# Edge gathers on two semaphores, with GpSimd's wait for a landing moved half a round later and passed to DVE by a third

## What was changed

The gathers signal one of two semaphores, by the parity of their round. GpSimd no longer waits for round r-1 before it issues round r: it issues four gathers of round r, waits for all eight of round r-1, and adds one to a third semaphore, then issues the other four. After the last round it waits once more and signals. The join on DVE waits for that third semaphore. The wait for the join of four rounds ago stays where it was.

```diff
-        s_rows = ph.sem("rows")
+        s_rows = [ph.sem(f"rows{i}") for i in range(2)]
+        s_landed = ph.sem("landed")
...
+            def landed(r):
+                pool.wait_ge(s_rows[r % 2], (r // 2 + 1) * (16 * GT))
+                pool.sem_inc(s_landed, 1)
+
             for r in range(ROUNDS):
-                if r:
-                    pool.wait_ge(s_rows, r * (16 * GT))
                 if r >= AHEAD:
                     pool.wait_ge(s_joined, r - AHEAD + 1)
                 for i in range(GT):
+                    if r and i == GT // 2:
+                        landed(r - 1)
                     t = SORTED + r * GT + i
                     pool.indirect_dma_start(rows[:, r % AHEAD, i, :], None, dr.table,
                                             bass.IndirectOffsetOnAxis(ap=g.src_idx[:, t:t + 1], axis=0)
-                                            ).then_inc(s_rows, 16)
+                                            ).then_inc(s_rows[r % 2], 16)
+            landed(ROUNDS - 1)
...
                 v.wait_ge(s_pre[GATHERED], r + 2)
-                v.wait_ge(s_rows, r * (16 * GT) + 16 * GT)
+                v.wait_ge(s_landed, r + 1)
```

## What the kernel has to compute

```python
m_in = jnp.concatenate([h[src], h[dst], edge_attr], axis=1)
msg = jax.nn.relu(m_in @ msg_w1 + msg_b1) @ msg_w2 + msg_b2
agg = jax.ops.segment_sum(msg, dst, num_segments=h.shape[0])
upd_in = jnp.concatenate([h, agg], axis=1)
upd = jax.nn.relu(upd_in @ upd_w1 + upd_b1) @ upd_w2 + upd_b2
return h + upd
```

## Baseline

| what | value |
|---|---|
| median of 3 runs | 3514.72 us (3503.59 to 3514.77) |
| the profiled execution: time, span | 3515.34 us, 3513.6 us |
| TensorE (PE) busy | 3152.2 us, 90% |
| VectorE (DVE) busy | 1664.7 us, 47% |
| ScalarE (ACT) busy | 1253.5 us, 36% |
| GpSimd (POOL) busy | 894.2 us, 25% |
| granted TensorE clock, mean | 0.963 |

### One profiled run, no edit

One profiled execution on the slowest core, in us unless ns is written; L12 is line 12 of the kernel. 1 busy time (PEld: TensorE's weight loads), 2 busy tenths in 40 slices (PEclk: granted clock), 3 DMA queues, 4 the chain that ended last, 5 costly groups with the idle time before them and its releaser, 6 DMA issues. The chain is left out here.

```text
span 3513.6 us, 84735 instructions
## 1 busy us (share of the span) xinstructions
PE 3152.2 (90%) x24546; PEld 2455.8 (70%) x24547; DVE 1664.7 (47%) x4537; ACT 1253.5 (36%) x3809; POOL 894.2 (25%) x938
## 2 busy tenths in 40 slices
PE   5988999998989989999789999999996788888888
PEld 3656666666774444444469999999885788777777
DVE  7977778888974430000444211111234454444444
ACT  6766777777760230000343222211233111111111
POOL 2000000000020000000057777300123656666651
PEclk8999999999999999999689999999997899999999
DMA  3012222333339468979134432322342444434342
GB/s 86 18 38 72 72 72 77 105 109 112 125 115 236 120 145 212 215 181 227 30 74 126 109 78 77 82 72 72 96 116 68 104 104 97 98 91 94 92 98 79
DMA packets 115781, 368.35 MB, mean 105 GB/s; under 512 B 37613, under 2 KB 54481, under 8 KB 102712
## 3 DMA queue, kind: packets, MB, share of 16 engines
q1 hardware_dynamic: 86647, 334.12, 34.5%
q0 software_dynamic: 25696, 29.21, 5.8%
q10 hardware_dynamic: 3154, 1.60, 0.2%
HBM read 278.22 MB, written 86.61 MB: 104 GB/s over the span
## 5 line engine op out<-in xcount | busy, mean ns | idle before, releaser
L2647 POOL DMA_INDIRECT edge_rows<-src_table,src_idx x432 | 458.6, 1062 | 292.7 <-DMA edge_rows<-src_table,src_idx 165.1
L2295 POOL DMA_INDIRECT slots<-lane,src_idx x352 | 342.1, 972 | 107.6 <-issue 107.6
L1422 PE MATMUL prop_ps<-rows,y 125*128 125x500 f32 (+1 forms) x798 | 305.5, 542 | 14.8 <-DMA rows<-adj_rows 8.0
L2837 PE MATMUL edge_ps<-edge_work 128*128 128x125 f32 x2128 | 284.1, 290 | 36.4 <-DVE m_agg_t L2696 36.4
L781 ACT ACTIVATE build_place<-build_place,w 128x128 f32<-128x128 bf16 x690 | 264.9, 402 | 142.2 <-DVE build_place L725 102.0
L851 PE MATMUL build_ps<-build_place 128*128 128x325 bf16 (+1 forms) x1380 | 298.3, 298 | 1.4 <-ACT build_place L781 0.4
L2837 PEld LDWEIGHTS edge_ps<-edge_work 128*128 128x128 f32 x2128 | 264.7, 202 | 44.0 <-issue 40.0
L843 PE MATMUL build_ps<-build_place 128*128 128x325 bf16 (+1 forms) x690 | 207.1, 300 | 66.7 <-DVE build_place L727 30.8
L1422 PEld LDWEIGHTS prop_ps<-rows,y 125*128 125x128 f32 x798 | 143.4, 191 | 174.6 <-issue 153.0
L725 DVE TENSOR_SCALAR build_place<-key_id,lane,one_w 128x128 f32<-128x128 f16 x690 | 237.5, 344 | 57.4 <-issue 28.6
L2818 PE MATMUL edge_ps<-m_store,edge_hot_t 125*128 x3192 | 220.0, 227 | 45.0 <-DVE edge_hot_t L2723 44.8
(11 more groups left out here) (466 smaller groups left out, 6266.2 us busy)
## 6 DMA issues: line engine op xcount, KB each, us to landing
rows<-adj_rows SPq DMA_DIRECT2D x62, 1367.2 KB
cnt_panels<-build_cnt SPq DMA_DIRECT2D x50, 683.6 KB
adj_rows<-rows SPq DMA_DIRECT2D x25, 1367.2 KB
n<-cnt_panels SPq DMA_DIRECT2D x40, 683.6 KB
orders_panel<-cnt_panels SPq DMA_DIRECT2D x40, 683.6 KB
edge_src_row<-slot_lanes SPq DMA_DIRECT2D x60, 250.0 KB
edge_dst_row<-slot_dst SPq DMA_DIRECT2D x60, 250.0 KB
h<-cnt_panels SPq DMA_DIRECT2D x20, 683.6 KB
```

The costliest lines, as they stand in the source:

```text
L1422: last = pe.matmul(ps[:, c, 0:n * B], (y[0:B] if h else g.h)[:, row, 0:D], rows[slot][:, b0 * B:(b0 + n) * B], start=at == 0, stop=at == N ...
L2295: pool.indirect_dma_start(dr.slots, bass.IndirectOffsetOnAxis(ap=g.src_idx[:, j:j + 1], axis=0), g.pay[:, j, :], None).then_inc(s_scattere ...
L2647: pool.indirect_dma_start(rows[:, r % AHEAD, i, :], None, dr.table, bass.IndirectOffsetOnAxis(ap=g.src_idx[:, t:t + 1], axis=0)).then_inc( ...
L2837: last = pe.matmul(bank, act[s][:, i, :], hot[s][:, i * B:(i + 1) * B], start=i == 0, stop=i == GT - 1)
```

## Forecast, written ahead of the run

The prediction took GpSimd's queue of gathers, dry once a round, to hold up DVE's joins, with TensorE and its exchange with DVE setting the round afterwards. Sum: 3514.7 - 66.6 + 8 = about 3456 us, range 3434 to 3486 us.

## Timing with the edit

Faster: a run takes 1.0% less time than it did.

| | before | after |
|---|---|---|
| median | 3510.86 us (3503.59 to 3514.77, 4 runs) | 3478.09 us (3473.51 to 3483.97, 4 runs) |
| ratio to before | | 0.9896, 95% interval 0.9877 to 0.9916 |
| first to last join (the profiled executions) | 711.6 us | 672.5 us |
| after the last join | 58.7 us | 61.9 us |
| granted TensorE clock, mean | 0.963 | 0.969 |

A forecast was written before the change was run, and what follows sets the result against it.

The forecast's parts named there:

- four issues cover the drain: GpSimd's round boundaries: four gathers take about 5.4 us, the drain 3.1 us; a round costs 10.9 us, not 13.9.
- issue would be no slower without the break: GpSimd's gathers: unbroken issue is no slower, borne out by 352 scatters at 0.97 us each with only issue gaps.
- later word to DVE would be free: DVE's joins: learning of a landing a little later costs only while no round is in hand.
- the joins' 66.6 us would come off the time, with 8 us given back: Edge stage: DVE's 66.6 us of join waits vanish; TensorE and its exchange with DVE then give back 8 us.
- The rival of the prediction: GpSimd's gathers: two rounds in flight make an issue 1.95 us, not 1.36; 92 us more, about 3607 us; slower: 0.04.

## Review

### Why the prediction was right in direction and range, and too large in size

Three words recur: a join is DVE's addition of a round of gathered rows, the stage runs from the first join to the last, and the destination one-hots are what DVE makes for TensorE right behind a join.

**The main cause.** GpSimd no longer lets its queue of gathers run dry between rounds: its wait for landings fell from 165.1 to 4.3 us, DVE's joins no longer wait for gathered rows (66.6 us to none), and the stage from first to last join shrank from 711.6 to 672.5 us. The whole kernel went from 3510.86 to 3478.09 us (ratio 0.9896, 0.9877 to 0.9916). With the same semaphores and the same hop to DVE, but the landing awaited at the boundary in the old order, the ratio was 1.0015 (0.9991 to 1.0039): the gain is in the move, not in the semaphores.

**That four issues cover the drain** (5.4 us of issuing against 3.1 us of waiting for the round before to land) was right: 4.3 us of landing wait were left, and GpSimd got ahead by the four buffers, shown by its new wait of 72.2 us for free ones. That issue would be no slower without the break, inferred from the scatters of an earlier stage, was nearly right: gathers went from 1.06 to 1.10 us each, 19 us in all, which came out of that slack.

**That later word to DVE would be free** was right: with the wait behind all eight gathers the ratio was 0.9913 and the stage 672.3 us.

**That the joins' 66.6 us would come off the time, with 8 us given back,** was too large: 58.6 us were forecast; the kernel gained 33 us and the stage 39 us. This is the term that was mis-sized. TensorE is the engine that sets the stage, and it went on working through most of a DVE wait, with sums and with the next group's first matmuls. Its own wait for the one-hots behind the join was 43.8 us in the kernel before and 22.5 us after, a fall of 21.3 us; 17 us of the wait belong, before and after, to 19 groups of edges that reach into a second block of destinations (0.91 us each), where one buffer has to be reused. The rest of the 39 us is 18.6 us of TensorE's busy time. Cut into pieces of 3 us, the stage had 34 pieces of 238 with a granted clock under 0.9 (down to 0.5, the 1.2 GHz level) before and 21 of 224 after. Instead of the 8 us, about 27 us were given back in the stage (66.6 less 39.1), and 34 us in the whole time: the waits that used to hide behind the join's wait came out as longer waits for TensorE's sums (+25.6 us) and for destination rows (+17.2 us), less some 15 us in smaller waits, in busy time and in gaps that the trace puts down to nothing.

The same stage under eight kernels, by how long all 54 joins waited for gathered rows (us, but for the ratio); "one-hot waits" are TensorE's for the destination one-hots. In the two rows "awaited second" GpSimd waits at the boundary of rounds, first for the join of four rounds ago and then for the landing, with the new semaphores; it signals DVE ahead of the next gather or behind it. "Waits swapped" is the kernel before with only these two waits in that order. "Old order" is the landing first, then the join:

| what was run | ratio | join waits | one-hot waits | TensorE busy | stage |
|---|---|---|---|---|---|
| the kernel after | 0.9896 | 0 | 22.5 | 585.8 | 672.5 |
| no gather after round four | 0.9911 | 0 | 20.4 | 593.7 | 676.5 |
| landing awaited after one gather | 0.9932 | 56.1 | 35.0 | 598.8 | 702.2 |
| semaphores alone, old order | 1.0015 | 66.7 | 45.8 | 596.0 | 707.6 |
| the kernel before | 1 | 66.6 | 43.8 | 604.4 | 711.6 |
| awaited second, signal behind the first gather | 1.0059 | 85.4 | 49.4 | 609.3 | 724.7 |
| awaited second, signal first | 1.016 | 119.6 | 74.9 | 612.5 | 755.4 |
| the kernel before, waits swapped | 1.016 | 125.5 | 71.0 | 624.0 | 762.2 |

The first 67 us of join wait lengthen the stage by 39 us, the next 53 to 59 us by 44 to 51 us: the price of one microsecond of it rises from 0.6 to some 0.85.

**The rival of the prediction,** that gathers of two rounds in flight slow each other or the row loads, has a true core and hardly a price here. An issue with its gap went from 1.36 to 1.39 us, not to the 1.95 us that it feared. Without gathers after the fourth round DVE's wait for destination rows was 28.3 us instead of 43.8 us, but the stage was 676.5 us against 672.5 us, with 4 us less idle time of TensorE and 8 us more busy time at a lower clock. So little about the gathers is left to gain.

**What stays open.** The profiled stage fell by 39 us, the medians by 33 us; the profiled execution after began its joins 4.5 us later and took 3.2 us longer behind them, which no edit explains. Why the clock was lowered less often is not shown either: without gathers after the fourth round, with no join wait at all, 30 of 226 pieces were under 0.9, so at equal waits the clock alone moved TensorE's busy time by 8 us. What share of the 18.6 us the change itself brought can't be told from these runs.

### What to carry to other kernels

Price a wait by what the bounding engine loses, not by its length on the engine that waits: here 67 us of waiting on VectorE were worth 21 us of TensorE's idle time and, with its clock, 39 us of the stage. A queue that is fed in rounds should be refilled before it is drained; half a round ahead was enough, a whole round no worse, one gather ahead too little (landing waits of 129.2 us were left). When moving one of two waits in front of the same instruction, keep the one that really blocks first: swapping them alone cost this kernel 1.6%. And see what the shifted engine then runs into: 28 of the 50 us that the gathers lost by the swap came from one gather a round that now began beside a VectorE instruction.

### What the runs showed of the hardware that was not expected

- **Order of two waits on GpSimd.** With the wait for the join first (nearly always met) and the wait for the landing second, the smallest gap between two rounds of gathers was 2.2 to 2.3 us, with the landing first 1.8 us. This held with one semaphore for all gathers and with two by parity; why the order lengthens the gap is not shown. The swap also raised the gathers' own time from 459 to 487 us, for the reason in the next point.
- **Gathers beside VectorE: who starts first decides.** The one-hot for the sums (1.27 us, two tensors read from SBUF) slows a gather only when the gather begins while it runs. Such gathers took 1.31 us on average in the kernel before (88 of them) and 1.46 us in the kernel after (103); one that began beside the one-hot's last 0.4 us took some 1.2 us, one that began 1.0 us before its end some 1.8 us, as if it stood until the one-hot was done. A gather already under way when a one-hot began took 0.94 us (41 before, 42 after), as did one beside nothing (117, 119) and one that began beside the join, which reads one operand from PSUM (48, 21). One that began beside a destination one-hot, which reads one tensor, took 1.06 us (83, 92). The runs moved this about: with GpSimd signalling DVE ahead of the round's first gather the second gather took 1.57 us, with the signal behind that gather 0.98 us. The Trainium skill, GPSIMD Engine Reference, Specifications, has GpSimd's SBUF interfaces shared with VectorE, with contention where a VectorE instruction has two SBUF inputs or runs in a two-port mode. The trace agrees for the one-hot for the sums; in which mode the destination one-hots run no trace here shows.
- **Two semaphores for two rounds in flight.** The Trainium skill, DMA: Bandwidth & Descriptors, on why a DMA increments its semaphore by 16, says that a count shared by two DMAs in flight can be reached before the first has landed. Here the semaphores by parity that this asks for, with the hop to DVE, cost 0.15% (interval from -0.09 to +0.39%). No run here shared one semaphore between rounds in flight.
- **Addresses from registers on TensorE.** With one more address of eight matmuls in each sum taken from a register, these matmuls themselves took as long as before (275 ns in the median), but the next groups waited 95.9 us for TensorE's own queue instead of 29.1 us, 67 us more, against 34.7 us of waiting that the edit removed. The edit changed VectorE's waits too, and no run had the addresses alone; with VectorE freed in another way and TensorE's program unchanged that wait was 26.2 us.
